# Cross-attention and a mixture of experts on one core: VectorE's routing of the second half of the tokens, in one piece or in four

## The chip, the cores and the metric

The kernel runs on one core of a Trainium2 chip. The metric is the device time of one execution in microseconds (us), the median over several runs. A core has five engines that each work through a queue of their own in order: TensorE (PE in the profile; its weight loads are PEld), VectorE (DVE), ScalarE (ACT), GpSimd (POOL) and SyncE (SP). They wait for each other through semaphores.

## The reference

The input x has 4 batches of 256 tokens with 128 channels; the context has 1601 keys a batch. All is float32.

```python
x = x + xattn(layernorm(x), ctx)                 # one head, scores clipped to +-100, softmax over 1601 keys
h = layernorm(x).reshape(1024, 128)
scores = softmax(h @ router_weight.T + router_bias)          # 8 experts
topk_w, topk_idx = top_k(scores, 2)                          # ties go to the lower index
gu = einsum('th,ehn->ten', h, gate_up_proj) + gate_up_bias   # n = 2*256
gate, up = minimum(gu[..., :256], 7), clip(gu[..., 256:], -7, 7)
act = (up + 1) * gate * sigmoid(1.702 * gate)
down = einsum('tei,eih->teh', act, down_proj) + down_bias
x = x + sum over the two chosen experts of down * topk_w
```

## The kernel before, in words

The 1024 tokens stand as eight tiles of 128. The first half of the kernel (up to about 75 us) is the attention, tile by tile. The second half is the experts: every expert is computed for every token, and its result is scaled by the token's routing weight, which is zero for the experts that were not chosen.

An expert step is one expert on one half of the tokens (512 tokens, four tiles). There are 16 steps, numbered 0 to 15 here, in the order of PAIR_STEPS: experts 0 and 1 on the first half, experts 0 and 1 on the second half, then experts 2 and 3 in the same way, and so on. A step runs through the engines so:

- TensorE, `gate_up` (L913 to L915): four blocks of three products of 128x512 into the banks S. Three, because each float32 operand is split into a high and a low part. The first waits for the expert's split weights w_hi and w_lo (`w_ready`).
- ScalarE: `silus` (L497) and `ups` (L503), each for two blocks.
- VectorE: `clip_ups` (L819) and `product` (L828) for each of the two blocks. A product makes a tile of 128x512 (named xT in even steps and act_odd in odd ones) that the down product reads.
- TensorE, `down` (L1116): 16 rows in the trace, in pairs, into the banks T. It waits for the step's first product ahead of the first pair, and for its second ahead of the second pair.
- ScalarE, `scale_y` (L523): the result times the routing weight, four instructions. GpSimd, `add_expert` (L349): adds it to the sum, 128x512.

TensorE's queue holds `gate_up` two steps ahead of `down`: down(2), gate_up(4), down(3), gate_up(5), and so on. VectorE also splits the weights of the experts to come, `split_w_hi` (a cast, L755) and `split_w_lo` (a subtraction, L760): those of expert 2 in step 2 and those of expert 3 in step 3. There are two buffers for these weights; step 4 reads the first and step 5 the second.

The routing of a half of the tokens is a chain on VectorE after GpSimd's power has made the exponentials `ex` (L308): the sum (L713), its inverse (L718), the probabilities `prob` (L723), then for each pair of experts the comparison "equal" (L735) and "greater" (L736), the mask for equal ones (L737), their sum `beats` (L738), and at last rank, weight and scaled weight (L744, L745, L748). The last sets `route_ready`, for which ScalarE waits ahead of `scale_y` of step 2, the first step of the second half.

The order on each engine is written out by hand. On VectorE, before the change, all of step 2 comes first, then the whole routing of the second half, then all of step 3. The helper `link` makes an instruction count up the semaphore `chain` and makes VectorE wait for that count at once.

Of the kernel before, what the change touches and what calls it, by code (L numbers as in the profile page):

```python
# [28 lines left out]
ALU = mybir.AluOpType  # L29
# [52 lines left out]
def build(nc, x, ctx_in, ctxT_in, att_w, more_w, rows, gu, dn, db, out):  # L82
    es = ExitStack()
    with es:
        def sb(name, shape, dt=F32):
            return es.enter_context(nc.sbuf_tensor(name, shape, dt))

        def sem(name):
            return es.enter_context(nc.semaphore(name))
# [22 lines left out]
        before = sb("before", [P, EXPERTS, EXPERTS])  # L112
# [47 lines left out]
        prob = sb("prob", [P, TILES, EXPERTS])  # L160
# [55 lines left out]
        r_done, logit_ready, ldiff_ready, exp_ready = sem("r_done"), sem("logit_ready"), sem("ldiff_ready"), sem("exp_ready")  # L216
        lmax_ready, esum_ready, esum_inv_ready = sem("lmax_ready"), sem("esum_ready"), sem("esum_inv_ready")
        prob_ready, beats_ready, route_ready = sem("prob_ready"), sem("beats_ready"), sem("route_ready")
        chain = sem("chain")

        w_ready = sem("w_ready")
# [55 lines left out]
        def _(pool):  # L277
# [33 lines left out]
            def keys_lo(b, half):  # L311

                pool.wait_ge(keys_hi_ready, (b - 1) * 2 + half + 1)
                for c in range(half * 2, half * 2 + 2):
                    c0, _, w = SCORE_CHUNKS[c]
                    nc.gpsimd.tensor_tensor(ct_lo[b % 2][:, c0:c0 + w], keysT_sb[:, b - 1, c0:c0 + w],  # L316
                                            ct_hi[b % 2][:, c0:c0 + w].bitcast(F32), ALU.subtract).then_inc(keys_lo_ready, 1)
# [25 lines left out]
            def add_expert(step, k):  # L343
                _, h = PAIR_STEPS[k]
                pool.wait_ge(y_scaled, step + 1)
                acc = x1[:, h * HALF:(h + 1) * HALF, :].rearrange("p t d -> p (t d)")
                if not isinstance(step, int) or step >= 1:
                    pool.wait_ge(y_added, step)
                nc.gpsimd.tensor_tensor(acc, acc, y_sb[:, k % 2, :], ALU.add).then_inc(y_added, 1)  # L349
# [16 lines left out]
        def _(act):  # L366
# [36 lines left out]
            def keys_hi(b, half):  # L403

                c0, w = SCORE_CHUNKS[2 * half][0], sum(w for _, _, w in SCORE_CHUNKS[2 * half:2 * half + 2])
                act.wait_ge(keysT_in[b - 1], 16)
                if b >= 2:
                    act.wait_ge(s_done, (b - 1) * TPB * NCH)
                nc.scalar.activation(ct_hi[b % 2][:, c0:c0 + w], keysT_sb[:, b - 1, c0:c0 + w],  # L409
                                     ACT.Copy).then_inc(keys_hi_ready, 1)  # L410
# [157 lines left out]
        def _(dve):  # L568
            links = [0]

            def link(ins):

                links[0] += 1
                ins.then_inc(chain, 1)
                dve.wait_ge(chain, links[0])
# [122 lines left out]
            def logit_differences(b):  # L698

                s = slice(b * TPB, (b + 1) * TPB)  # L700
                dve.wait_ge(lmax_ready, b + 1)
                nc.vector.tensor_tensor(logit[:, s, :], logit[:, s, :],
                                        lmax[:, s].unsqueeze(2).to_broadcast([P, TPB, EXPERTS]),
                                        ALU.subtract).then_inc(ldiff_ready, 1)

            def half(h):
                return slice(h * HALF, (h + 1) * HALF)


            def sum_exponentials(h):  # L710
                s = half(h)
                dve.wait_ge(exp_ready, 1 + 2 * h)
                nc.vector.tensor_reduce(esum[:, s], ex[:, s, :], AX.X, ALU.add).then_inc(esum_ready, 1)  # L713
# [6 lines left out]
            def route_probabilities(h):  # L720
                s = half(h)
                dve.wait_ge(esum_inv_ready, h + 1)
                nc.vector.tensor_tensor(prob[:, s, :], ex[:, s, :], esum_inv[:, s].unsqueeze(2).to_broadcast([P, HALF, EXPERTS]),  # L723
                                        ALU.mult).then_inc(prob_ready, 1)

            def route_compare(h):

                s = half(h)
                cube = [P, HALF, EXPERTS, EXPERTS]
                b4 = beats[:].rearrange("p (t e) j -> p t e j", e=EXPERTS)  # L730
                t4 = ties[:].rearrange("p (t e) j -> p t e j", e=EXPERTS)
                other, own = prob[:, s, :].unsqueeze(2).to_broadcast(cube), prob[:, s, :].unsqueeze(3).to_broadcast(cube)
                dve.wait_ge(const_ready, SETUP_CONSTS)
                dve.wait_ge(prob_ready, h + 1)
                link(nc.vector.tensor_tensor(t4, other, own, ALU.is_equal))  # L735
                nc.vector.tensor_tensor(b4, other, own, ALU.is_gt)  # L736
                link(nc.vector.tensor_tensor(t4, t4, before[:].unsqueeze(1).to_broadcast(cube), ALU.mult))  # L737
                nc.vector.tensor_tensor(beats[:], beats[:], ties[:], ALU.add).then_inc(beats_ready, 1)  # L738

            def route_weights(h):  # L740

                s = half(h)
                dve.wait_ge(beats_ready, h + 1)
                link(nc.vector.tensor_reduce(rank[:, s, :], beats[:].rearrange("p (t e) j -> p t e j", e=EXPERTS), AX.X, ALU.add))  # L744
                link(nc.vector.scalar_tensor_tensor(w_route[:, s, :], rank[:, s, :], float(TOP_K), prob[:, s, :],  # L745
                                                    ALU.is_lt, ALU.mult))

                nc.vector.tensor_scalar(w_scaled[:].rearrange("p (e t) -> p t e", t=TILES)[:, s, :], w_route[:, s, :],  # L748
                                        1.0 / ALPHA, None, ALU.mult).then_inc(route_ready, 1)

            def split_w_hi(e, buf, steps=0):

                if not isinstance(steps, int) or steps:
                    dve.wait_ge(gu_done, steps * 4)
                nc.vector.tensor_copy(w_hi[buf][:], gu_sb[:, bass.ds(e * (2 * HIDDEN), 2 * HIDDEN)]).then_inc(w_hi_ready, 1)  # L755

            def split_w_lo(e, buf):

                dve.wait_ge(w_hi_ready, e + 1)
                nc.vector.tensor_tensor(w_lo[buf][:], gu_sb[:, bass.ds(e * (2 * HIDDEN), 2 * HIDDEN)],  # L760
                                        w_hi[buf][:].bitcast(F32), ALU.subtract).then_inc(w_ready, 1)
# [54 lines left out]
            def clip_ups(step, k, ih):  # L816

                dve.wait_ge(up_ready, step * 2 + ih + 1)
                nc.vector.tensor_scalar(up[:, k % 2, ih, :], up[:, k % 2, ih, :], 2.0 * LIMIT, 1.0 - LIMIT,  # L819
                                        ALU.min, ALU.add).then_inc(up_clipped, 1)  # L820

            def product(step, k, ih):

                dve.wait_ge(up_clipped, step * 2 + ih + 1)
                dve.wait_ge(silu_ready, step * 2 + ih + 1)
                if not isinstance(step, int) or step >= 2:
                    dve.wait_ge(y_done, step - 1)
                nc.vector.scalar_tensor_tensor(act_t[k % 2][:, ih, :], gate[:, k % 2, ih, :], SILU_LIMIT,  # L828
                                               up[:, k % 2, ih, :], ALU.min, ALU.mult).then_inc(act_ready, 1)

            def expert(step, k, split=None):
                clip_ups(step, k, 0)
                product(step, k, 0)
                clip_ups(step, k, 1)
                if split is not None:
                    split_w_hi(split, k % 2, step + 1)
                product(step, k, 1)
                if split is not None:
                    split_w_lo(split, k % 2)
# [4 lines left out]
            invert_sums(last)  # L844
            route_probabilities(0)
            route_compare(0)
            route_weights(0)
            clip_ups(0, 0, 0)
# [14 lines left out]
            add_router_bias(last)  # L863
            logit_maximum(last)
            logit_differences(last)
            expert(2, 2, split=2)
            sum_exponentials(1)
            invert_exponentials(1)
            route_probabilities(1)
            route_compare(1)  # L870
            route_weights(1)
            expert(3, 3, split=3)
            with dve.Fori(1, PAIRS - 1) as i:
                for k in range(4):
                    e, h = PAIR_STEPS[k]
# [333 lines left out]
```

## Time and profile before

| | |
|---|---|
| median of three runs | 157.55 us (157.43 to 157.68) |
| the profiled execution | 157.56 us |
| its span, from the first to the last instruction | 155.8 us |
| TensorE busy | 147.8 us, 95% of the span |
| VectorE busy | 102.4 us, 66% |
| ScalarE busy | 100.7 us, 65% |
| GpSimd busy | 49.7 us, 32% |
| granted clock of TensorE | 1.00 |
| chain that ended last, by engine | PE 78%, DVE 9%, ACT 4% |

Times in the trace count from the start of the span. Of each row in a timeline the first number is the start, the second the duration; "x16" is the number of instructions that the row merges. A bracket at the end gives the idle time of the engine before the row and what ended it. Rows overlap by up to 0.1 us, since an engine begins an instruction while the one before drains.

### The profile page before, as it was taken

Reading aid. Unit: us, or ns where it says so; the run is one execution under the profiler, and the core shown is the slowest. Engines: PE = TensorE matmul, PEld = TensorE weight load, DVE = VectorE, ACT = ScalarE, POOL = GpSimd, SP = SyncE. Lnnn points to the kernel's source line nnn. Section 1 sums busy time; section 2 is a strip of 40 time slices with the busy share of each in tenths; the row PEclk is TensorE's granted clock in tenths of the full one; section 3 lists DMA queues with packets and bytes.
Section 4 is the critical chain, followed back from the end, with each engine's and each line's share of the span. In section 5 each row is a group of like instructions: output and inputs, shape, how many; then the busy total and the mean of one; then the engine's idle time right before and its main releaser. Section 6 shows DMA issues by size and latency. Waiting matters only on the chain.

```text
span 155.8 us, 3023 instructions
## 1 busy us (share of the span) xinstructions
PE 147.8 (95%) x1004; PEld 134.7 (86%) x1004; DVE 102.4 (66%) x288; ACT 100.7 (65%) x205; POOL 49.7 (32%) x49
## 2 busy tenths in 40 slices
PE   7798799999999999999999995999999999999993
PEld 7688699999999999989888884888888888887892
DVE  0678958386859595863784999557654377552773
ACT  3183878757484736568866748567788677778450
POOL 1256529243505300300067733212333311333020
PEclk9999999999999999999999999999999999999999
DMA  4979999700000000000000000000000000000022
GB/s 120 367 292 405 386 404 376 217 6 4 0 2 0 4 0 0 4 2 0 0 0 4 0 0 0 0 4 0 2 0 0 0 0 0 0 4 0 4 67 67
DMA packets 5909, 10.69 MB, mean 69 GB/s; under 512 B 380, under 2 KB 3080, under 8 KB 5896
## 3 DMA queue, kind: packets, MB, share of 16 engines
q1 hardware_dynamic: 4968, 10.00, 17.8%
q10 hardware_dynamic: 928, 0.53, 1.2%
q8 instruction: 7, 0.11, 0.3%
q14 instruction: 6, 0.05, 0.1%
HBM read 10.00 MB, written 0.52 MB: 68 GB/s over the span
## 4 chain that ended last, share of the span: by engine, by line
PE 78%; DVE 9%; ACT 4%; issue 2%; POOL 2%; DMA 2%; DVEq 0%
PE T L1116 15%; PE O L1010 13%; PE S L913 12%; PE S L915 11%; PE S L914 11%; PE T L994 6%; DMA x_sb<-in_x 2%; POOL rstd L286 1%; PE S L1116 1%; DVE w_hi L755 1%; DVE sc L630 1%; ACT pr L418 1%; POOL ct_lo L324 1%; PE M L947 1%; PE M L1033 1%
## 5 line engine op out<-in xcount | busy, mean ns | idle before, releaser
L819 DVE TENSOR_SCALAR up<-up 128x512 f32<-128x512 f32 x32 | 15.0, 470 | 26.4 <-ACT up L503 26.4
L349 POOL TENSOR_TENSOR x<-x,xn 128x512 f32<-128x512 f32 x13 | 17.3, 1328 | 39.3 <-ACT xn L523 39.3
L523 ACT ACTIVATE xn<-T,w_scaled 128x128 f32<-128x128 f32 x56 | 16.0, 368 | 17.9 <-PE T L1116 13.6
L426 ACT ACTIVATE pT<-T 128x512 f32<-128x512 f32 (+1 forms) x32 | 15.4, 513 | 18.4 <-PE T L994 18.4
L913 PE MATMUL S<-x_hi,w_hi 128*128 128x512 f32 x64 | 26.8, 419 | 0.0
L1010 PE MATMUL O<-pT,ctx_sb 128*128 128x128 f32 (+1 forms) x208 | 25.9, 275 | 0.2 <-ACT pT L426 0.2
L914 PE MATMUL S<-x_lo,w_hi 128*128 128x512 f32 x64 | 25.3, 395 | 0.0
L915 PE MATMUL S<-x_hi,w_lo 128*128 128x512 f32 x64 | 25.3, 395 | 0.0
L1010 PEld LDWEIGHTS O<-pT,ctx_sb 128*128 128x128 f32 (+1 forms) x208 | 24.6, 192 | 0.6 <-ACT pT L426 0.5
L630 DVE TENSOR_SCALAR_CACHE_REDUCE sc<-S,clip_hi 128x400 f32<-128x400 f32 (+1 forms) x32 | 18.9, 630 | 8.7 <-PE S L915 8.4
L497 ACT ACTIVATE keysT_sb<-S,gate_bias 128x512 f32<-128x512 f32 x32 | 22.5, 704 | 1.7 <-PE S L915 1.7
L503 ACT ACTIVATE up<-S,up_bias 128x512 f32<-128x512 f32 x32 | 22.4, 701 | 0.0
L286 POOL TENSOR_TENSOR rstd<-ve,minus_half 128x2 f32<-128x2 f32 (+1 forms) x7 | 7.5, 1074 | 36.9 <-DVE ve L673 27.6
L316 POOL TENSOR_TENSOR ct_lo<-keysT_sb,ct_hi 128x400 fp32r<-128x400 f32 (+1 forms) x12 | 12.4, 1058 | 14.0 <-ACT ct_hi L409 14.0
L1116 PEld LDWEIGHTS T<-dn_sb,xT 128*128 128x128 f32 x128 | 15.4, 192 | 0.6
L1116 PEld LDWEIGHTS T<-dn_sb,act_odd 128*128 128x128 f32 x112 | 13.6, 191 | 2.6 <-DVE act_odd L828 1.9
L994 PE MATMUL T<-ident,pr 128*128 128x128 f32 (+1 forms) x104 | 15.1, 274 | 0.6 <-ACT pr L418 0.6
L1116 PE MATMUL T<-dn_sb,act_odd 128*128 (+1 forms) x112 | 14.0, 277 | 1.7 <-DVE act_odd L828 1.7
L1116 PE MATMUL T<-dn_sb,xT 128*128 128x128 f32 (+1 forms) x128 | 15.6, 275 | 0.0
L915 PEld LDWEIGHTS S<-x_hi,w_lo 128*128 128x128 f32 x64 | 12.0, 188 | 3.0
L913 PEld LDWEIGHTS S<-x_hi,w_hi 128*128 128x128 f32 x64 | 12.1, 189 | 2.1
L914 PEld LDWEIGHTS S<-x_lo,w_hi 128*128 128x128 f32 x64 | 12.1, 189 | 2.1
(127 smaller groups left out, 243.9 us busy)
## 6 DMA issues: line engine op xcount, KB each, us to landing
keysT_sb<-in_ctxT SPq DMA_DIRECT2D x3, 801.0 KB, 10.0
ctx_sb<-in_ctx SPq DMA_DIRECT2D x3, 768.0 KB
gu_sb<-in_gu SPq DMA_DIRECT2D x1, 2048.0 KB, 15.0
ctx_sb<-in_ctx SPq DMA_DIRECT2D x3, 256.0 KB, 4.5
x_sb<-in_x ACTq DMA_DIRECT2D x1, 384.0 KB, 5.2
keysT_sb<-in_ctxT SPq DMA_DIRECT2D x1, 289.0 KB, 5.5
out_x<-xn SPq DMA_DIRECT2D x1, 256.0 KB, 2.3
out_x<-xn SPq DMA_DIRECT2D x2, 128.0 KB, 1.8
```

The source lines that it names most:

```text
L349: nc.gpsimd.tensor_tensor(acc, acc, y_sb[:, k % 2, :], ALU.add).then_inc(y_added, 1)
L426: nc.scalar.activation(pT[0:rows, t0:t0 + m, :].rearrange("p t q -> p (t q)"), T[bank][0:rows, 0:m * P], ACT.Copy).then_inc(t_free[bank], 1)
L497: nc.scalar.activation(gate[:, k % 2, ih, :], S[2 * ih][:], ACT.Silu, bias=gate_bias[:, bass.ds(col + ih, 1)], scale=ALPHA).then_inc(silu_ ...
L503: nc.scalar.activation(up[:, k % 2, ih, :], S[2 * ih + 1][:], ACT.Relu, bias=up_bias[:, bass.ds(col + 2 + ih, 1)]).then_inc(up_ready, 1)
L523: ins = nc.scalar.activation(y_sb[:, k % 2, t * DIM:(t + 1) * DIM], T[k % 2][:, t * DIM:(t + 1) * DIM], ACT.Copy, scale=w_scaled[:, bass.d ...
L630: nc.vector.tensor_scalar(sc[:, n % 2, c0:c0 + w], S[c][:, 0:w], clip_hi[:, n:n + 1], None, ALU.min, ALU.max, accum_out=row_max[:, n, c:c ...
L913: nc.tensor.matmul(dst, a_hi, b_hi, start=True, stop=False)
L914: nc.tensor.matmul(dst, a_hi, b_lo, start=False, stop=False)
L915: return nc.tensor.matmul(dst, a_lo, b_hi, start=False, stop=True)
L994: ins = nc.tensor.transpose(T[bank][0:rows, (t - t0) * P:(t - t0 + 1) * P], pr[:, n % 2, t * P:t * P + rows], ident[:])
L1010: ins = nc.tensor.matmul(O[:, q * P:(q + 1) * P], ctx_sb[b][0:rows, t, :], pT[0:rows, t, :], start=(t == 0), stop=(t == KT - 1))
L1116: ins = nc.tensor.matmul(dst, act_t[k % 2][:, ih, t * P:(t + 1) * P], dn_sb[:, bass.ds((e * 2 + ih) * DIM, DIM)], start=(ih == 0), stop=(i ...
```

## The change

It takes VectorE's instructions of step 2, of the second half's routing and of step 3 out of their three blocks and writes them in one list. The routing now stands in four pieces: the sum, inverse, probabilities and "equal" between the two products of step 2; "greater", the mask and `beats` after the split of expert 2; rank, weight and scaled weight between the two products of step 3. In step 3 the cast w_hi stands behind the second product instead of ahead of it. `route_compare` is cut into three functions, and two waits of the helper `link` become the semaphores `ties_ready` and `earlier_ready`.

```diff
-            def route_compare(h):
-
-                s = half(h)
+            def compare_operands(h):
+
                 cube = [P, HALF, EXPERTS, EXPERTS]
...
+            def find_ties(h):
+
+                b4, t4, other, own, earlier = compare_operands(h)
                 dve.wait_ge(const_ready, SETUP_CONSTS)
                 dve.wait_ge(prob_ready, h + 1)
-                link(nc.vector.tensor_tensor(t4, other, own, ALU.is_equal))
+                nc.vector.tensor_tensor(t4, other, own, ALU.is_equal).then_inc(ties_ready, 1)
+
+            def find_beats(h):
+
+                b4, t4, other, own, earlier = compare_operands(h)
+                dve.wait_ge(ties_ready, h + 1)
                 nc.vector.tensor_tensor(b4, other, own, ALU.is_gt)
-                link(nc.vector.tensor_tensor(t4, t4, before[:].unsqueeze(1).to_broadcast(cube), ALU.mult))
+                nc.vector.tensor_tensor(t4, t4, earlier, ALU.mult).then_inc(earlier_ready, 1)
+
+            def add_ties(h):
+
+                dve.wait_ge(earlier_ready, h + 1)
                 nc.vector.tensor_tensor(beats[:], beats[:], ties[:], ALU.add).then_inc(beats_ready, 1)
+
+            def route_compare(h):
+                find_ties(h)
+                find_beats(h)
+                add_ties(h)
...
             add_router_bias(last)
             logit_maximum(last)
             logit_differences(last)
-            expert(2, 2, split=2)
+            clip_ups(2, 2, 0)
+            product(2, 2, 0)
             sum_exponentials(1)
             invert_exponentials(1)
             route_probabilities(1)
-            route_compare(1)
+            find_ties(1)
+            clip_ups(2, 2, 1)
+            split_w_hi(2, 0, 3)
+            product(2, 2, 1)
+            split_w_lo(2, 0)
+            find_beats(1)
+            add_ties(1)
+            clip_ups(3, 3, 0)
+            product(3, 3, 0)
             route_weights(1)
-            expert(3, 3, split=3)
+            clip_ups(3, 3, 1)
+            product(3, 3, 1)
+            split_w_hi(3, 1, 4)
+            split_w_lo(3, 1)
             with dve.Fori(1, PAIRS - 1) as i:
```

## Rows read from the trace of the kernel before

**Rows 1.** Waits of TensorE from 75 us on: in total, times, longest

```profile
PE T L1116 <- DVE act_odd L828: 1.7, 1, 1.7
```

**Rows 2.** Windows by step: length, busy PE, PEld, DVE, ACT, POOL, clock, DMA

```profile
92.11:98.68 6.57, 4.85 (x31) 4.11 (x30) 6.26 (x13) 3.45 (x8) 1.26 (x1) 1.00 0.00 0
98.68:103.27 4.59, 4.59 (x32) 4.05 (x30) 3.02 (x7) 3.45 (x8) 1.29 (x1) 1.00 0.01 4
```

**Rows 3.** Timeline of TensorE, down products of steps 2 and 3, step 5's first

```profile
90.41 1.95 PE L1116 MATMUL T<-dn_sb,xT 128*128 128x128 f32 x16
...
95.00 0.38 PE L1116 MATMUL T<-dn_sb,act_odd 128*128 128x128 f32 x2
97.10 1.83 PE L1116 MATMUL T<-dn_sb,act_odd 128*128 128x128 f32 x14 [1.72 <-DVE act_odd L828]
98.68 0.48 PE L913 MATMUL S<-x_hi,w_hi 128*128 128x512 f32 x1
```

**Rows 4.** Timeline of VectorE, steps 2 and 3 and the routing

```profile
86.74 1.46 DVE L819 TENSOR_SCALAR up<-up 128x512 f32<-128x512 f32 x1 [0.24 <-ACT up L503]
88.12 0.41 DVE L755 CAST w_hi<-gu_sb 128x512 fp32r<-128x512 f32 x1
...
89.06 0.68 DVE L760 TENSOR_TENSOR w_lo<-gu_sb,w_hi 128x512 fp32r<-128x512 f32 x1
...
90.09 0.86 DVE L723 TENSOR_TENSOR prob<-ex,esum_inv 128x32 f32<-128x32 f32 x1
91.05 0.43 DVE L735 TENSOR_TENSOR ties<-prob 128x256 f32<-128x256 f32 x1
91.51 0.42 DVE L736 TENSOR_TENSOR beats<-prob 128x256 f32<-128x256 f32 x1
...
92.30 0.43 DVE L738 TENSOR_TENSOR beats<-beats,ties 128x256 f32<-128x256 f32 x1
92.77 0.42 DVE L744 TENSOR_REDUCE rank<-beats 128x32 f32<-128x256 f32 x1
...
93.44 0.20 DVE L748 TENSOR_SCALAR w_scaled<-w_route 128x32 f32<-128x32 f32 x1
93.54 0.42 DVE L819 TENSOR_SCALAR up<-up 128x512 f32<-128x512 f32 x1
93.99 0.69 DVE L828 SCALAR_TENSOR_TENSOR act_odd<-keysT_sb,up 128x512 f32<-128x512 f32 x1
94.60 0.42 DVE L819 TENSOR_SCALAR up<-up 128x512 f32<-128x512 f32 x1
94.93 1.51 DVE L755 CAST w_hi<-gu_sb 128x512 fp32r<-128x512 f32 x1
96.37 0.68 DVE L828 SCALAR_TENSOR_TENSOR act_odd<-keysT_sb,up 128x512 f32<-128x512 f32 x1
96.97 0.68 DVE L760 TENSOR_TENSOR w_lo<-gu_sb,w_hi 128x512 fp32r<-128x512 f32 x1
```

**Rows 5.** Timeline of GpSimd: the power, and the adds of steps 0 to 2

```profile
83.79 2.90 POOL L308 TENSOR_TENSOR ex<-e_base,logit 128x16 f32<-128x16 f32 x1 [0.91 <-DVE logit L702]
86.65 1.27 POOL L349 TENSOR_TENSOR x<-x,xn 128x512 f32<-128x512 f32 x1
89.08 1.81 POOL L349 TENSOR_TENSOR x<-x,xn 128x512 f32<-128x512 f32 x1 [1.17 <-ACT xn L523]
94.89 1.26 POOL L349 TENSOR_TENSOR x<-x,xn 128x512 f32<-128x512 f32 x1 [4.00 <-ACT xn L523]
```

**Rows 6.** The products' line: duration in ns, least, median, most

```profile
L828 DVE SCALAR_TENSOR_TENSOR xT<-keysT_sb,up x16: 681/693/694, 75.1 to 145.0; 128x512 f32<-128x512 f32 x16
L828 DVE SCALAR_TENSOR_TENSOR act_odd<-keysT_sb,up x16: 677/692/693, 80.2 to 150.5; 128x512 f32<-128x512 f32 x16
```

**Rows 7.** Timeline of ScalarE: scaling of step 2, last block of step 4

```profile
93.68 1.14 ACT L523 ACTIVATE xn<-T,w_scaled 128x128 f32<-128x128 f32 x4 [2.36 <-DVE w_scaled L748]
...
96.40 0.73 ACT L503 ACTIVATE up<-S,up_bias 128x512 f32<-128x512 f32 x1
```

More of the change, by code:

```diff
@@ L218, in build @@
         prob_ready, beats_ready, route_ready = sem("prob_ready"), sem("beats_ready"), sem("route_ready")
+        ties_ready, earlier_ready = sem("ties_ready"), sem("earlier_ready")
         chain = sem("chain")
@@ L731, in route_compare @@
                 t4 = ties[:].rearrange("p (t e) j -> p t e j", e=EXPERTS)
-                other, own = prob[:, s, :].unsqueeze(2).to_broadcast(cube), prob[:, s, :].unsqueeze(3).to_broadcast(cube)
+                other, own = prob[:, half(h), :].unsqueeze(2).to_broadcast(cube), prob[:, half(h), :].unsqueeze(3).to_broadcast(cube)
+                return b4, t4, other, own, before[:].unsqueeze(1).to_broadcast(cube)
+            def find_ties(h):
+                b4, t4, other, own, earlier = compare_operands(h)
                 dve.wait_ge(const_ready, SETUP_CONSTS)
                 dve.wait_ge(prob_ready, h + 1)
-                link(nc.vector.tensor_tensor(t4, other, own, ALU.is_equal))
+                nc.vector.tensor_tensor(t4, other, own, ALU.is_equal).then_inc(ties_ready, 1)
+            def find_beats(h):
+                b4, t4, other, own, earlier = compare_operands(h)
+                dve.wait_ge(ties_ready, h + 1)
                 nc.vector.tensor_tensor(b4, other, own, ALU.is_gt)
-                link(nc.vector.tensor_tensor(t4, t4, before[:].unsqueeze(1).to_broadcast(cube), ALU.mult))
+                nc.vector.tensor_tensor(t4, t4, earlier, ALU.mult).then_inc(earlier_ready, 1)
+            def add_ties(h):
+                dve.wait_ge(earlier_ready, h + 1)
                 nc.vector.tensor_tensor(beats[:], beats[:], ties[:], ALU.add).then_inc(beats_ready, 1)
+            def route_compare(h):
+                find_ties(h)
+                find_beats(h)
+                add_ties(h)
             def route_weights(h):
```

## The prediction

> **What bounds the kernel now.** I read the page first: TensorE is busy 95% of the span, and it holds most of the chain that ended last. So only time in which TensorE stands still can be won, and only a new standstill of TensorE can lose. The waits of the expert stage, asked by engine, then show a single wait of TensorE in all sixteen steps: 1.7 us in the second matrix product (the "down" product), for a product tile of VectorE [rows 1]. The windows by step put it in its place: the step from 92.11 to 98.68 takes 6.57 us, the one behind it 4.59 us, at a granted clock of 1.00 in both [rows 2]. The excess, 6.57 - 4.59 = 1.98 us, is all that the change can win here.
>
> The timeline of TensorE says what is missing [rows 3]. Step 3's down product starts at 95.00, does 2 of its 16 rows and stops until 97.10. Its other group, at 90.41, took 92.11 - 90.41 = 1.70 us, about 0.21 a pair of rows, so the second pair was wanted at 95.21. It ran 0.05 us after VectorE's second product of step 3 ended (96.37 + 0.68 = 97.05 [rows 4]). After the restart 14 rows took 98.68 - 97.10 = 1.58 us instead of 1.49. A stall therefore costs the lateness (end of the input + 0.05, less the wanted time) and 0.09 more.
>
> VectorE's timeline shows why it was late [rows 4]. From 89.74, when w_lo of step 2 ends, to 93.54, when step 3's clip starts, it only routes. Three of its instructions are stretched: a clip to 1.46 us, a small `prob` to 0.86, a w_hi cast to 1.51, where its neighbours of the same form take 0.42 (clip) and 0.41 (cast). Each stands beside one of GpSimd's adds of 128x512 and ends just behind it [rows 5]. The cast starts at 94.93, 0.04 us after the add at 94.89, and ends 0.29 us behind the add's end (96.15): it did its 0.41 us from 0.12 us before that end; the clip, which ends at 88.20 beside an add that ends at 87.92, did its 0.42 from 0.14 before. I use 0.13. `prob` ends 0.06 behind its add. The reverse is there too: w_lo at 89.06 started before the add of 89.08, ended at 89.74, and the add took 1.81 us, ending 90.89, 1.15 behind w_lo. So the one that starts first runs, and the other waits for it whole.
>
> **The change part by part.** No arithmetic, DMA or ScalarE instruction is added or removed; two `chain` waits become two semaphores. What moves is the order on VectorE between step 2's first product and step 3's end. Nothing on SP's queue stands behind it.
>
> *Small routing moves ahead of step 2's second clip.* The sum of exponentials waits for GpSimd's power, which ends 83.79 + 2.90 = 86.69 [rows 5]. Behind this wait stand the second clip and product of step 2; the clip had to wait until 86.74 for ScalarE anyway, so the wait itself costs nothing. The add of step 0 follows the power at 86.65 and ends at 87.92; now `prob` and not the clip waits for it. The equality starts 0.16 behind the add, as it did at 91.05: 88.08. Clip, cast and product follow without a wait. Clip to cast is 0.33 (94.60 to 94.93), and I use 0.34 for the equality to the clip; cast to product is 0.34 (88.12 to 89.06 less the 0.60 of 96.37 to 96.97). The product starts at 88.08 + 0.34 + 0.33 + 0.34 = 89.09. Before it started at 88.46. TensorE wants it ended at 90.41 + 0.21 = 90.62, so 0.6 us late is hidden by TensorE's gate product.
>
> *The product meets GpSimd's second add (89.08), a tie.* The product reads two tiles in SBUF, as `prob` and w_lo do. No row shows a product beside an add: all 32 took 0.68 to 0.69 us [rows 6]. One bound is that it never waits, the other that it behaves as `prob` did. I take the second, the nearest row by its operands. The Trainium skill, "SBUF — State Buffer", section "Who interferes with whom", says that a VectorE instruction with two SBUF inputs contends with a GpSimd instruction that reads SBUF, that the first to issue holds the ports for its whole length, and that the other blocks. By it 0.96 to 0.99 us of the gain is lost below; with a product that is free of it, 0.38. `prob` agrees with it at 0.86 us; for this form of instruction no run shows it yet.
> (a) Product first: it ends 89.78, the add 1.15 later at 90.93, and w_lo, queued behind, at 90.93 - 0.13 + 0.68 = 91.48. No stall.
> (b) Add first: it ends 90.35, the product 90.35 - 0.13 + 0.69 = 90.91; TensorE stalls 90.96 - 90.62 + 0.09 = 0.43. w_lo ends 91.51.
> Gate products need w_lo only at 92.11: covered by 0.6.
>
> *The rest of the routing.* Call w_lo's end E. From it: -0.08 greater-than, +0.79 over the mask to the add of ties (91.51 to 92.30), +0.34 clip (step 3), +0.45 product, +0.61 rank, +0.67 w_scaled, +0.10 clip, +0.45 product [rows 4]. The last product starts at E + 3.33 and ends at E + 4.02: 95.50 in (a), 95.53 in (b). TensorE wanted it at 95.21 in (a): stall 95.55 - 95.21 + 0.09 = 0.43; in (b) it is 0.43 later itself, wants it at 95.64, and does not stall. So the old stall of 1.98 shrinks to 0.43 in either order, as the cast no longer stands in front of the product.
>
> *Cast and w_lo of step 3 stand last.* w_scaled ends at E + 2.98 = 94.46 (a) or 94.49 (b), against 93.64. ScalarE scales 0.04 behind it and the add of step 2 starts 1.25 behind it (93.64 to 94.89 [rows 5, 7]): 95.71 or 95.74. The cast starts at E + 3.93, w_lo 0.33 later: 95.74 or 95.77, that is 0.03 behind the add, as the cast was 0.04 behind it before. So w_lo waits now: the add ends 1.26 later at 96.97 or 97.00, w_lo at 97.52 or 97.55. Before, it ended at 97.65 and nobody waited, as step 5's gate product came at 98.68. Now that product is wanted at 95.00 + 1.70 + 0.43 = 97.13 and gets 97.57 or 97.60: a new stall of 0.44 or 0.47, and 0.09. This is what is late next. Lost again in all: 0.43 + 0.53 = 0.96 or 0.43 + 0.56 = 0.99.
>
> Sum: 1.98 - 0.97 = 1.01 us won. The profiled execution took 157.56 us (span 155.8 and 1.8 around it), the median is 157.55, so they are interchangeable: 156.55.
>
> *One more tie.* ScalarE is now back to back from scale to scale: 96.40 + 0.73 - 93.68 = 3.45 us [rows 7]. It starts the next at about 94.48 + 3.45 - 0.10 = 97.83, and the add of step 3 at 97.83 + 1.14 + 0.07 = 99.04. VectorE starts step 4's second product at 97.52 - 0.08 + 0.45 + 0.61 + 0.45 = 98.95 to 99.0. If the add is first, the product ends 99.04 + 1.27 - 0.13 + 0.69 = 100.87 where TensorE wants it at 97.66 + 2.89 + 0.21 = 100.76 (gate to down: 92.11 to 95.00): 0.16 + 0.09 = 0.25 lost, 156.8. The product is ahead by a hair, so I put a small part of it in: **156.6**.
>
> **The rivals.**
> 1. *The product is free of GpSimd's adds.* Then E is 89.08 + 1.27 - 0.13 + 0.68 = 90.90, the last product ends at 94.92, in time, and w_lo ends at 96.94: 96.99 - 96.70 + 0.09 = 0.38 lost, 1.60 won, 155.96. For it: no product was ever stretched; against: none stood beside an add. The same time comes out if w_lo gets ahead of the add in step 3 (its margin is 0.03 us): only 0.43 lost, 156.0.
> 2. *Nothing is late next:* all ties fall for VectorE, 157.56 - 1.98 = 155.58.
> 3. *VectorE only swaps its work.* Its list is the same, and step 5's gate product now hangs on the last item. If one more instruction waits for an add whole (1.1 us), w_lo ends near 98.6 and step 5 starts at 98.7, where it did before, with 0.09 for the restart: 157.6. For it: three such waits are in this stretch already. Against: GpSimd has three adds there, and each blocked one instruction in my sum too.
> 4. *Slower: the collision of product and add repeats in the later steps.* Each costs 0.25. With 0.97 lost, four repeats return all but nothing (1.97), from the fifth on the kernel is slower by 0.25 for each; at six 158.0. Place: the second product of steps 4 to 14. For it: ScalarE's chain, pushed late in step 4, sets the adds. Against: the step from 98.68 holds an add of 1.29 us and TensorE has 4.59 busy of 4.59 [rows 2], and ScalarE has 1.1 us a step to catch up.
>
> **How the numbers follow.** Forecast (156.4 to 156.9) 0.50; rival 1, 155.9 to 156.1, 0.30; rival 2, 0.08; rival 3, 0.07; rival 4, 0.05. The range takes in the forecast and rivals 1 and 2, and stops short of 3 and 4: 155.5 to 157.1, with 0.12 left out. A difference of 0.2%, 0.3 us, is what can be told from no change; so faster 0.88, same 0.07, slower 0.05.
>
> **What would show it.** Step 3's down product without its 1.7 us gap, or with one under 0.4 us there or in step 2. `prob` stretched beside the add of 86.65, and the second product of step 2 or w_lo behind it beside the next. w_lo of step 3 stretched to about 1.8 us, with TensorE waiting for it ahead of step 5's gate product, which starts near 97.7. All steps from step 6 at 4.59 us. The prediction is wrong if products beside an add keep 0.69 us (then 156.0), if w_lo of step 3 is not stretched, or if steps behind step 5 grow.

## The result, and the profile after

The changed kernel takes 157.01 us, the median of six runs (156.73 to 157.22), against 157.56 us for the kernel before in the same comparison (157.43 to 157.87). The ratio is 0.9961, with a 95% interval of 0.9947 to 0.9974: faster by 0.55 us, clear of noise and small. The profiled execution took 156.96 us, with a span of 155.2.

TensorE's waits from 75 us on (line, what released it; in total, times, longest) show three where one of 1.7 us stood [rows 1]:

```profile
PE S L944 <- DVE w_lo L779: 0.2, 1, 0.2
PE T L1147 <- DVE xT L847: 0.2, 1, 0.2
PE T L1147 <- DVE act_odd L847: 0.2, 1, 0.2
```

This view understates them: a matmul's recorded end reaches over the gap behind it (TensorE's rows overlap by up to 0.25 us, not by 0.1). The windows by step (length, busy time of PE, PEld, DVE, ACT, POOL, clock, DMA) do not; each begins with a gate product, as those of [rows 2] do:

```profile
92.14:97.62 5.48, 5.10 (x31) 4.18 (x30) 5.28 (x12) 3.09 (x8) 1.27 (x1) 1.00 0.00 0
97.62:102.68 5.06, 4.87 (x29) 4.14 (x29) 4.82 (x8) 3.80 (x9) 1.30 (x1) 1.00 0.01 3
102.68:107.27 4.59, 4.59 (x32) 4.05 (x30) 2.13 (x5) 3.46 (x8) 1.29 (x1) 1.00 0.00 0
```

The step that took 6.57 us takes 5.48, 0.89 over the undisturbed 4.59. The next one, which took 4.59 before, takes 5.06, 0.47 over. From there on all is as it was. Of the 1.98 us that TensorE lost, 0.89 + 0.47 = 1.36 are lost again, and 0.62 is won; the two profiled executions differ by 0.60.

TensorE's timeline places the three stalls (compare [rows 3]):

```profile
95.03 0.38 PE L1147 MATMUL T<-dn_sb,act_odd 128*128 128x128 f32 x2
95.58 1.83 PE L1147 MATMUL T<-dn_sb,act_odd 128*128 128x128 f32 x14 [0.17 <-DVE act_odd L847]
97.62 0.50 PE L944 MATMUL S<-x_hi,w_hi 128*128 128x512 f32 x1 [0.21 <-DVE w_lo L779]
...
100.53 0.38 PE L1147 MATMUL T<-dn_sb,xT 128*128 x2
101.10 1.82 PE L1147 MATMUL T<-dn_sb,xT 128*128 x14 [0.19 <-DVE xT L847]
102.68 0.47 PE L944 MATMUL S<-x_hi,w_hi 128*128 128x512 f32 x1
```

Step 3's second pair of rows was wanted at 95.03 + 0.21 = 95.24 and ran at 95.58: 0.34, and 0.09 for the restart, is 0.43. Step 5's gate product was wanted 1.58 behind that, at 97.16, and ran at 97.62: 0.46. Step 4's down product has the third: wanted at 100.74, run at 101.10, 0.36 and 0.09, with 0.02 in the gate product.

VectorE's timeline shows what TensorE waited for, and GpSimd's what VectorE waited for (compare [rows 4, 5]):

```profile
87.19 0.81 DVE L724 TENSOR_TENSOR prob<-ex,esum_inv 128x32 f32<-128x32 f32 x1
88.11 0.43 DVE L740 TENSOR_TENSOR ties<-prob 128x256 f32<-128x256 f32 x1
...
89.12 0.69 DVE L847 SCALAR_TENSOR_TENSOR xT<-keysT_sb,up 128x512 f32<-128x512 f32 x1
89.72 1.78 DVE L779 TENSOR_TENSOR w_lo<-gu_sb,w_hi 128x512 fp32r<-128x512 f32 x1
...
94.83 0.69 DVE L847 SCALAR_TENSOR_TENSOR act_odd<-keysT_sb,up 128x512 f32<-128x512 f32 x1
95.44 0.42 DVE L774 CAST w_hi<-gu_sb 128x512 fp32r<-128x512 f32 x1
95.90 1.67 DVE L779 TENSOR_TENSOR w_lo<-gu_sb,w_hi 128x512 fp32r<-128x512 f32 x1
...
99.11 1.83 DVE L847 SCALAR_TENSOR_TENSOR xT<-keysT_sb,up 128x512 f32<-128x512 f32 x1
```

```profile
86.69 1.27 POOL L350 TENSOR_TENSOR x<-x,xn 128x512 f32<-128x512 f32 x1
89.12 1.83 POOL L350 TENSOR_TENSOR x<-x,xn 128x512 f32<-128x512 f32 x1 [1.17 <-ACT xn L524]
95.75 1.27 POOL L350 TENSOR_TENSOR x<-x,xn 128x512 f32<-128x512 f32 x1 [4.80 <-ACT xn L524]
99.10 1.30 POOL L350 TENSOR_TENSOR x<-x,xn 128x512 f32<-128x512 f32 x1 [2.08 <-ACT xn L524]
```

Each of the four adds stretches one VectorE instruction: `prob`, the two w_lo and the last product. The order of starts decides which waits: at 89.12 the product and the add start together, the product runs in its 0.69 us and the add takes 1.83, and w_lo, which is next on VectorE, waits for the add in turn (1.78 us); at 99.10 the add is 0.01 us ahead, and the product takes 1.83.

### The profile page after: what moved, and what is told of

The parts are those of the page before. It is cut to its first block, busy times and chain, and to the rows that moved or that the text cites. A ratio compares the mean times of both kernels' runs of the same rounds, so it can differ in the third digit from the quotient of the medians.

```text
span 155.2 us, 3023 instructions
## 1 busy us (share of the span) xinstructions
PE 149.2 (96%) x1004; PEld 136.0 (88%) x1004; DVE 103.2 (66%) x288; ACT 100.8 (65%) x205; POOL 49.8 (32%) x49
## 4 chain that ended last, share of the span: by engine, by line
PE 78%; DVE 10%; POOL 4%; ACT 3%; issue 3%; DVEq 0%
PE T L1147 14%; PE O L1041 13%; PE S L944 11%; PE S L946 10%; PE S L945 10%; PE T L1025 6%; PE S L951 3%; POOL ex L309 2%; DVE xT L847 2%; DVE up L838 1%; PE S L1147 1%; DVE w_lo L779 1%; DVE sc L631 1%; ACT pr L419 1%; POOL rstd L287 1%
## 5 line engine op out<-in xcount | busy, mean ns | idle before, releaser
L838 DVE TENSOR_SCALAR up<-up 128x512 f32<-128x512 f32 x32 | 13.9, 434 | 24.7 <-ACT up L504 24.7
```

## The experiments

Theory C (collision): VectorE's instructions are held off by GpSimd's adds, and step 3 is late for that, before the change and after it. Theory O (order): the work that stands in VectorE's list ahead of the products makes them late, wherever the adds lie. Each kernel was timed 4 to 11 times beside the kernel before; the adds of a step are those that GpSimd makes of that step's result.

| kernel | median us | ratio to before, 95% interval |
|---|---|---|
| before order, adds of steps 1 to 3 late | 155.72 | 0.9884 (0.9869 to 0.9899) |
| changed, adds of steps 1 to 3 late | 155.66 | 0.9881 (0.9866 to 0.9895) |
| changed, add of step 3 late | 156.68 | 0.9947 (0.9934 to 0.9960) |
| changed, cast ahead of the product | 156.09 | 0.9913 (0.9897 to 0.9929) |
| before order, cast behind the product | 157.13 | 0.9976 (0.9965 to 0.9986) |
| changed, adds of steps 1 to 3 half as late | 155.52 | 0.9871 (0.9856 to 0.9886) |
| changed, small adds | 155.62 | 0.9881 (0.9864 to 0.9897) |
| before order, small adds | 155.80 | 0.9894 (0.9878 to 0.9910) |

The kernel before took 157.58 us in the comparison of the first four and 157.53 in that of the others. Runs of one kernel scatter by 0.2 to 0.7 us, and in the profiles step 4's gate product, which no version disturbs, starts anywhere from 91.69 to 92.30 us. So single stalls are read from the length of the steps in the trace, and only the totals from the times.

### The adds late, in the old order

```diff
             for k in range(4):
+                if k == 1:
+                    pool.wait_ge(act_ready, 10)
                 add_expert(k, k)
```

> The kernel before, with its old order on VectorE; only GpSimd's adds of steps 1 to 3 wait until step 4's second product is done. Theory C (collision): VectorE's instructions stand still while an add holds them off, and that, not the place of the routing, made step 3 late. Then prob takes 0.17 instead of 0.86 and the cast of step 3 0.41 instead of 1.51; step 3's second product ends at 97.05 - 0.69 - 1.10 = 95.26, TensorE loses 95.31 - 95.21 + 0.09 = 0.19 instead of 1.98: 157.56 - 1.79 = 155.8 us, without any reordering. Theory O (order): 3.9 us of routing in front of step 3 is what made it late; the adds only take gaps. Then at most some 0.3 us goes: 157.2 to 157.6.

Measured: 155.72 us. VectorE's list is that of the kernel before, piece for piece. Its timeline (compare [rows 4]):

```profile
90.04 0.19 DVE L725 TENSOR_TENSOR prob<-ex,esum_inv 128x32 f32<-128x32 f32 x1
...
94.23 0.42 DVE L757 CAST w_hi<-gu_sb 128x512 fp32r<-128x512 f32 x1
94.56 0.69 DVE L830 SCALAR_TENSOR_TENSOR act_odd<-keysT_sb,up 128x512 f32<-128x512 f32 x1
```

`prob` takes 0.19 us instead of 0.86, the cast 0.42 instead of 1.51, and step 3's second product ends at 95.25 (expected 95.26). From step 4's gate product to step 5's 96.89 - 92.07 = 4.82 us pass, 0.23 over 4.59. All but these 0.23 of the 1.98 us were made by two collisions. The routing still stands in one block of 3.2 us ahead of step 3.

### The adds late, in the new order

The same two lines in the changed kernel.

> The changed kernel with the same delay of GpSimd's adds of steps 1 to 3. Theory C: w_lo of step 2 takes 0.68 instead of 1.78, step 3's second product ends near 94.4 (wanted at 95.24), w_lo of step 3 is ready near 95.4 (wanted at 96.7), step 4's second product is not held off: the three stalls of 0.43, 0.46 and 0.47 are gone, 157.01 - 1.36 = 155.65 us. If the adds that now come in a row push ScalarE's scaling of steps 3 and 4 too late, some tenths come back: up to 156.2. Theory O: the stalls come from the length of VectorE's list, and 156.7 to 157.0 is left.

Measured: 155.66 us. Steps 3 and 4 are without a stall (4.59 and 4.62 us from gate product to gate product). The next takes 105.94 - 101.17 = 4.77, 0.18 over. ScalarE's scaling of step 3 (start, duration) waits for GpSimd now:

```profile
99.40 1.14 ACT L526 ACTIVATE xn<-T,w_scaled 128x128 f32<-128x128 f32 x4 [2.68 <-POOL x L350]
```

It starts at 99.40 where the changed kernel starts it at 97.82, and what stands behind it on ScalarE and VectorE moves with it: step 5's second product ends at 104.20. TensorE wants it at 104.07 + 0.21 = 104.28. That is 0.08 us in time, but with the 0.16 us that TensorE took to go on in step 4 of the changed kernel (100.94 to 101.10) it is 0.08 late, and 0.09 for the restart make 0.17. No row names this wait; that it hangs on the late scaling is tested below. Against the old order with late adds (155.72) the new order is worth nothing that can be told from the times.

### The add of step 3 late, alone

The same two lines with `k == 3`.

> The changed kernel; only GpSimd's add of step 3 waits for step 4's second product. Theory C: this product takes 0.69 instead of 1.83, and the 0.47 us that TensorE lost in step 4's down product are back: 156.55 us; the stalls of step 3 (0.43) and ahead of step 5's gate product (0.46) stay. Theory O: step 4's product was late because VectorE had w_lo of step 3 in front of it: no change, 157.0.

Measured: 156.68 us. Step 4's second product takes 0.69 us at 98.91, the add follows at 99.68, and the step takes 102.03 - 97.42 = 4.61 instead of 5.06. The step ahead of it still takes 5.48. The stall of 0.47 was the add's alone. The median falls by 0.33 and not by 0.47 us; with a scatter of 0.5 us in both kernels that tells nothing against the trace.

### The cast ahead of the product again

```diff
             clip_ups(3, 3, 1)
-            product(3, 3, 1)
             split_w_hi(3, 1, 4)
+            product(3, 3, 1)
             split_w_lo(3, 1)
```

> The changed kernel with the cast of step 3 in front of the second product again, as before the change; the routing stays in its four pieces. Theory C: the product starts 0.34 later (ends near 95.86, TensorE loses 0.66 there instead of 0.43), but w_lo starts some 0.1 us ahead of GpSimd's add and is ready near 96.4, so step 5's gate product does not wait (0.46 back), and step 4's second product is ahead of the next add (0.47 back): 157.01 - 0.46 - 0.47 + 0.23 = 156.3 us. Theory O: the cast's place is what the change won by, and putting it back costs: 157.2 to 157.5.

Measured: 156.09 us, 0.9 us less than the changed kernel, with more work ahead of the product that TensorE waits for. VectorE and GpSimd in that stretch:

```profile
94.95 0.68 DVE L847 SCALAR_TENSOR_TENSOR act_odd<-keysT_sb,up 128x512 f32<-128x512 f32 x1
95.55 0.68 DVE L779 TENSOR_TENSOR w_lo<-gu_sb,w_hi 128x512 fp32r<-128x512 f32 x1
96.75 0.90 DVE L838 TENSOR_SCALAR up<-up 128x512 f32<-128x512 f32 x1 [0.52 <-ACT up L504]
...
98.86 0.69 DVE L847 SCALAR_TENSOR_TENSOR xT<-keysT_sb,up 128x512 f32<-128x512 f32 x1
```

```profile
95.64 1.73 POOL L350 TENSOR_TENSOR x<-x,xn 128x512 f32<-128x512 f32 x1 [4.79 <-ACT xn L524]
98.98 1.71 POOL L350 TENSOR_TENSOR x<-x,xn 128x512 f32<-128x512 f32 x1 [1.61 <-ACT xn L524]
```

w_lo starts 0.09 us ahead of the add, and the add waits; step 4's second product starts 0.12 ahead of the next, and again the add waits. Only the stall at step 3's product is left: 97.27 - 92.05 = 5.22, 0.63 over, and the next step takes 4.59. Moving the cast behind the product, one part of the change, bought 0.20 us there (0.63 to 0.43) and cost the two others.

### The cast behind the product, in the old order

```diff
-            expert(3, 3, split=3)
+            clip_ups(3, 3, 0)
+            product(3, 3, 0)
+            clip_ups(3, 3, 1)
+            product(3, 3, 1)
+            split_w_hi(3, 1, 4)
+            split_w_lo(3, 1)
```

> The kernel before with one part of the change alone: in step 3 the cast w_hi stands behind the second product; the routing stays in one block. Theory C: the add of step 2 starts at 94.89, 0.16 us before the product would (95.05), so now the product is held off and not the cast: it ends near 94.89 + 1.26 - 0.13 + 0.69 = 96.71, TensorE loses 96.76 - 95.21 + 0.09 = 1.64 instead of 1.98: 157.2 us. Theory O: the product is freed of the 1.43 us in front of it and TensorE loses 95.79 - 95.21 + 0.09 = 0.67: 156.3 us.

Measured: 157.13 us. The collision changes its victim:

```profile
95.24 1.65 DVE L828 SCALAR_TENSOR_TENSOR act_odd<-keysT_sb,up 128x512 f32<-128x512 f32 x1
96.82 0.42 DVE L755 CAST w_hi<-gu_sb 128x512 fp32r<-128x512 f32 x1
```

with the add at 95.09. The product takes 1.65 us where the cast took 1.51, and from gate product to gate product 98.53 - 92.30 = 6.23 us pass: 1.64 over, as Theory C expected. Theory O had 0.67.

### The adds held back by half

```diff
-                    pool.wait_ge(act_ready, 10)
+                    pool.wait_ge(act_ready, 9)
```

> The changed kernel, GpSimd's add of step 1 (and those behind it) held back only until step 4's first product is done, some 1.1 us sooner than where it waits for the second. Theory C: nothing on VectorE is held off up to there, so steps 3 and 4 are without stalls; the first add then holds off step 4's second product until about 98.7, which TensorE wants only at 99.6; ScalarE scales step 3 at 98.2 instead of 99.4, so step 5's products are in time too and the 0.2 us that the later add cost at step 5 are back: 155.45 us. If that 0.2 is not from the late scaling: 155.65 as with the later add.

Measured: 155.52 us. GpSimd's three adds run from 96.64 and hold off step 4's second product, which has room for it:

```profile
96.93 1.67 DVE L849 SCALAR_TENSOR_TENSOR xT<-keysT_sb,up 128x512 f32<-128x512 f32 x1
```

It ends at 98.60, and TensorE wants it at 99.16 + 0.21 = 99.37. The gate products start at 91.69, 96.28, 100.86 and 105.45: 4.59, 4.58 and 4.59, no stall left. ScalarE scales step 3 at 98.16. The 0.18 us of the later add at step 5 are gone from the trace; the medians differ by 0.14, within their intervals. This has the lowest median of all versions: 155.52 us against 157.53 before and 157.01 as changed; the intervals of the changed kernels with late and with small adds overlap with its own.

### Small adds at the old places, both orders

```diff
-                nc.gpsimd.tensor_tensor(acc, acc, y_sb[:, k % 2, :], ALU.add).then_inc(y_added, 1)
+                if isinstance(step, int) and 1 <= step <= 3:
+                    nc.gpsimd.tensor_tensor(acc[:, 0:8], acc[:, 0:8], y_sb[:, k % 2, 0:8], ALU.add).then_inc(y_added, 1)
+                else:
+                    nc.gpsimd.tensor_tensor(acc, acc, y_sb[:, k % 2, :], ALU.add).then_inc(y_added, 1)
```

> The changed kernel; GpSimd's adds of steps 1 to 3 add 8 of 512 columns each, at their old places (the rest of those three sums is left out). Theory C: an add of 8 columns holds VectorE off for little, so all three stalls (1.36 us) go, without any wait moved: 155.5 to 155.7 us. Theory O, or a stall that comes from the place or the semaphores of the adds and not from their length: 156.7 to 157.0 us.

> The kernel before with the same three adds of 8 columns. Theory C: as with the delayed adds in the old order, step 3's second product ends near 95.3 and 0.2 us is lost there: 155.8 us; the reordering is worth the 0.2 between this and the changed kernel with small adds. Theory O: 157.2 us or more.

Measured: 155.62 and 155.80 us. Both kernels leave out 504 of the 512 columns of three sums, so what they return is not the reference's result. Semaphores, waits and places are those of the full adds; only the length differs, and all three stalls of the changed kernel are gone (96.55 - 91.96 = 4.59, and 4.58 behind it). In the old order one step takes 96.80 - 91.95 = 4.85, 0.26 over. So it is the time for which the add runs, not its place in the queue. The reordering by itself, without collisions, is worth the 0.2 us between the two: 0.26 in the traces, 0.18 in the medians. The intervals of the two overlap, so it is the traces that show it.

## Why the prediction was right or wrong, by its steps

**What can be won.** Right: 1.98 us in one stall; the fastest version, which has no stall left, is 2.0 us faster than the kernel before. It needed more than this change.

**`prob` takes the first add.** Right: 0.81 us beside the add of 86.69, and "equal" starts at 88.11 (88.08 forecast).

**The product and the second add, a tie.** It came out as case (a): the product ran, the add waited, and w_lo took 1.78 us (ended 91.50; 91.48 forecast). The late half of the routing followed as added up: the last product ended at 95.52 (95.50), and the stall was 0.43 as forecast.

**The product may be held off by an add.** Right: no row of before had shown it, and the product of 99.11 shows it with 1.83 us, that of the fifth experiment with 1.65. The Trainium skill, "SBUF — State Buffer", section "Who interferes with whom", has it so for two inputs in SBUF; the trace agrees. With rival 1, a product free of the adds, 1.60 us would have been won.

**w_lo of step 3 is late next.** Right: the gate product waited 0.46 us for it (0.44 with 0.09 for the restart was forecast; the trace shows no more than 0.02 of restart here). The margin by which the add is first was mis-sized: w_lo waits for the cast's end and starts 0.46 behind its start, not 0.33, so the add leads by 0.15 us and not by 0.03.

**One more tie.** This is the step that missed. The prediction put the product ahead of step 3's add by a hair and took a small part of 0.25 us; the add was ahead by 0.01, and the stall was 0.47. Both starts came later than worked out, the add's by 0.06 (99.10, not 99.04) and the product's by 0.11 to 0.16 (99.11, not 98.95 to 99.0). Most of the product's delay could be read beforehand. The sum took 0.45 us from step 4's first clip to its product; the kernel before has 0.55 there:

```profile
97.57 0.41 DVE L819 TENSOR_SCALAR up<-up 128x512 f32<-128x512 f32 x1
98.12 0.69 DVE L828 SCALAR_TENSOR_TENSOR xT<-keysT_sb,up 128x512 f32<-128x512 f32 x1
```

With it the product is at 99.05 and the add at 99.04 is the first of the two. Of the 0.22 us by which the stall exceeds 0.25, 0.11 lie in the wait itself: TensorE ran 0.16 us after the product's end (100.94 to 101.10), and the sum had 0.05. The product's end is 0.07 later than worked out (100.94, not 100.87), and 0.04 are TensorE's own. Why the wait is longer there was not tried; the loop over the experts begins with that step. The forecast for this branch, 156.8, is 0.2 us from the measured 157.01, and the number given, 156.6, is 0.4 from it: 0.96 us were forecast to be won and 0.55 were. The direction held. The range held by 0.1 us: 157.01 lies outside the 156.4 to 156.9 that carried the forecast's chance of 0.50, and inside only because the range went on to 157.1. That is luck in part.

**Rivals 2 and 3.** Neither came. Three stalls were left and not none. One more instruction did wait for an add whole, as rival 3 has it (the product of 99.11, 1.14 us longer), but it stands behind w_lo and not ahead of it, and cost 0.47 us there.

**The slower rival.** It did not come: a product did collide with an add, but once. Behind that both kernels take the same time, 41.28 us from step 7's gate product to step 14's down product (107.27 to 148.55, and 107.87 to 149.15 before).

**What the prediction did not see** is how small the part of the order was. It read the three stretched instructions as the adds' doing, and still counted the whole gain as the new order's. The experiments show that the old order without the collisions is 1.8 us faster, and that the new order wins 0.6 us by changing which instruction each add meets. The reason given for the shrinking of the old stall, that the cast no longer stands in front of the product, is a small part of it: with the cast in front in the new order 0.63 us are lost there instead of 0.43, and with the cast behind in the old order 1.64 instead of 1.98. Most of the rest is that the add comes later in the new order (95.64 with the cast in front, 94.89 before) and no longer meets the cast, which takes 0.42 us there and not 1.51.

## What to carry to other kernels

When an instruction of VectorE takes three times what its neighbours of the same form take, look at what GpSimd ran beside it before reordering anything: here two lines that hold back GpSimd's adds, off the critical path, were worth 1.86 us in the old order, the new order of VectorE's list 0.55, and both together at best 2.0. This reordering moved the collisions and did not remove them; count for each add which instruction it meets next and who waits for that. Where two starts lie within 0.1 us of each other, give both branches a full price.

## What the runs showed of the hardware that was not expected

An add of 1.3 us holds off VectorE's clips, casts, products, subtractions and `prob` for its length; GpSimd's power of 2.9 us does not. In the changed kernel (start, duration) a clip and a product run inside it at their usual 0.43 and 0.69 us:

```profile
83.82 2.90 POOL L309 TENSOR_TENSOR ex<-e_base,logit 128x16 f32<-128x16 f32 x1 [0.91 <-DVE logit L703]
```

```profile
85.38 0.43 DVE L838 TENSOR_SCALAR up<-up 128x512 f32<-128x512 f32 x1 [1.64 <-ACT up L504]
85.84 0.69 DVE L847 SCALAR_TENSOR_TENSOR xT<-keysT_sb,up 128x512 f32<-128x512 f32 x1
```

So the rule that the prediction cites from the Trainium skill, "SBUF — State Buffer", section "Who interferes with whom", does not hold for the power. By it the first to issue holds the ports for its whole length; the power started 2.02 us ahead of the product, by its recorded span ended 0.19 behind it, and did not hold it off. Here the measurement decides. The power reads 16 elements a partition, the add 512; whether that is the reason was not tried.

Nor does the add hold off everything. In the kernel before, the routing's sum and inverse ran inside the add of 89.08 (to 90.89) at the 0.17 and 0.18 us that they take without an add, and only `prob` behind them waited:

```profile
89.66 0.17 DVE L713 TENSOR_REDUCE esum<-ex 128x4 f32<-128x32 f32 x1
89.87 0.18 DVE L718 RECIPROCAL esum_inv<-esum 128x4 f32<-128x4 f32 x1
```

And the order of two starts is decided by hundredths of a microsecond: 0.01 us at 99.10 made a product of 0.69 us into one of 1.83.
